# Two attention stages: exponentials transposed unweighed, the sums taken by a ones column, no unread products between the units

## The chip, the cores and the metric

The kernel runs on one core of one Trainium2 chip. The metric is the device time of one execution in microseconds (us), taken as the median of several runs. The profile is of one further execution.

## The reference

A tower of four layers. Each layer updates x (32 sequences of 64 tokens, 128 wide) by a gated cross-attention to the context ctx (32 sequences of 64 tokens, 96 wide), and then by a gated feed-forward part; three of these four parts choose among experts. The change touches the attention of layers 1 and 2. In both, 64 queries attend to 64 keys of the same sequence:

```
q = x' @ Wq     k = ctx' @ Wk     v = ctx'' @ Wv        # per sequence, split in heads
s = q . k / sqrt(d)                                     # layer 2: clipped to +-10000
p = exp(s - max(s)) / sum(exp(s - max(s)))
x = x + tanh(g) * ((p @ v, heads joined) @ Wo)          # layer 2: with biases
```

Layer 1 has 8 heads of d = 16 and layer-normed inputs, layer 2 has 16 heads of d = 8. All of it is float32.

## The kernel before, in words

Tokens stand on partitions: 2048 tokens are 16 tiles of 128. The attention of a layer goes over NG = 8 **groups** i of four sequences (GT = 256 tokens), and each group has UNITS = 4 **units** u. A unit of layer 1 is two heads of the four sequences, a unit of layer 2 four heads; `sub` is the number of 128-column pieces of its scores, 2 in layer 1 and 4 in layer 2. Each engine has its own program, written out by hand in the order in which the engine works; engines wait for each other by semaphores. The Python names are the same on all engines.

**TensorE** (`group`, near L1930) does for group i, in this order: for u = 0, 1, 2 the scores of (i, u) (`scores`, L1862), the transposes of the probabilities of unit (i-1, u+1) (`turn`, L1882, two or four matrices of 128x128) and the products of unit (i-1, u) with V (`values`, L1893); then scores(i, 3), `queries_keys(i+1)` (L1807, L1808), `turn(i, 0)`, values(i-1, 3), and the V rows of group i+1 (`value_rows`, L1839). Behind turn(i-1, 1) stands `project_out(i-2)` (L1924), the product of the attention outputs with Wo. Scores read 32 rows of the array. The keys are stored once for each of a unit's `sub` heads, with all other heads' rows masked to zero, so that one product gives several heads' scores. values has the V columns as the stationary matrix, 64 wide, and adds `sub` products into the rows of one 64x64 block; each head's numbers then stand in a strip of 32 rows.

`dense(bank, n)` (L1604) issues n products of a constant matrix with 256 columns in bf16 into a PSUM bank. Nobody reads their results. In the attention of layers 1 and 2, three of them stand in front of each turn and eight more in front of turn(i, 0); the first group has 12 in place of each missing turn and values, and 24 in place of the eight.

**VectorE** (`group`, near L965) does for each unit the maximum of the scores (`scores`, L883), in layer 2 the clip of the maximum (L887), the subtraction out of PSUM with the lower clip (L889) and a minimum with 0 over the whole unit (L891); in layer 1 the subtraction alone (L893). `inverse` (L899, L901) adds up the second halves of the sums and takes the reciprocal. `keys` (layer 1 L926 out of PSUM, layer 2 L921) writes the masked keys of group i+1, `add_group` (L948) adds the projected output of group i-2 to x, `group_statistics` (L962) takes the statistics of x for the norm that follows.

**ScalarE** (`group`, near L1480) does the exponentials (`expo`, L1414), the copies of the transposes out of PSUM (`probT`, L1418), the queries (L1435; in layer 2 also the keys with their bias, L1430), the copy of V into its padded layout (`values`, L1449), and `narrow` (L1468), four copies of 32x64 that bring a unit's output out of the 32-row strips into the 128x256 matrix that `project_out` reads.

**GpSimd** (`weigh_groups`) does the first halves of the sums (`total`, L504), the product of the exponentials with the reciprocals (`weigh`, L510), the staging of the context (`stage_context`, L498), and once a layer the memset of the padded V (L493).

PSUM banks in these stages: 0 and 1 scores, 2 and 3 transposes, 4 and 5 products with V, 6 queries and keys of the next group, 7 V rows and the projected output in turn. Since bank 7 serves two, `value_rows` waits for `x_added` and `project_out` for `v_ready`.

No DMA takes part in what the change touches. Layer 3's attention shares the Python functions, but keeps its order and its instructions.

## Time and profile before

Three runs took 1236.29 to 1243.92 us, median 1242.57.

| | before |
|---|---|
| profiled execution, its own time | 1233.29 us |
| its span | 1231.5 us |
| instructions | 23474 |
| mean granted clock of TensorE | 0.823 |
| TensorE products busy | 864.9 us (70%) |
| TensorE weight loads busy | 694.1 us (56%) |
| VectorE busy | 747.3 us (61%) |
| ScalarE busy | 489.7 us (40%) |
| GpSimd busy | 316.2 us (26%) |
| unread products, L1604, whole kernel | 482, 80.3 us |
| transposes, L1882, all layers | 320, 56.5 us |
| narrow copies, L1468 | 256, 52.1 us |

The profile is of one execution. Busy time is what the instructions of an engine took; products and weight loads of TensorE overlap, and matrix products are pipelined, so the times of rows that follow each other can overlap by a little. The granted clock says which share of 2.4 GHz the chip gave TensorE in a stretch: 1.00 is the full rate of 2.4 GHz, 0.50 is 1.2 GHz, and a value between them means that the stretch had some of each. A wait is time in which an engine stood idle, put down to the instruction that released it. In the trace, layer 1's attention runs to about 378 us, its groups behind the first from about 303 us, and layer 2's attention between about 505 and 642 us.

### The profile page before, as it was taken

Reading aid. Unit: us, or ns where it says so; the run is one execution under the profiler, and the core shown is the slowest. Engines: PE = TensorE matmul, PEld = TensorE weight load, DVE = VectorE, ACT = ScalarE, POOL = GpSimd, SP = SyncE. Lnnn points to the kernel's source line nnn. Section 1 sums busy time; section 2 is a strip of 40 time slices with the busy share of each in tenths; the row PEclk is TensorE's granted clock in tenths of the full one; section 3 lists DMA queues with packets and bytes.
Section 4 is the critical chain, followed back from the end, with each engine's and each line's share of the span. In section 5 each row is a group of like instructions: output and inputs, shape, how many; then the busy total and the mean of one; then the engine's idle time right before and its main releaser. Section 6 shows DMA issues by size and latency. Waiting matters only on the chain.

```text
span 1231.5 us, 23474 instructions
## 1 busy us (share of the span) xinstructions
PE 864.9 (70%) x8115; PEld 694.1 (56%) x8118; DVE 747.3 (61%) x1865; ACT 489.7 (40%) x1201; POOL 316.2 (26%) x402
## 2 busy tenths in 40 slices
PE   1335444059995683999976779983899999739881
PEld 1224221056774682566654679982677777529870
DVE  5867878963665335677657545646766566563334
ACT  1441427123774352355552433332343434315550
POOL 1000000001440572343430067740000000007771
PEclk9668677576997795787785789996999999958996
DMA  8300000005001118000000011118000000011114
GB/s 195 89 1 1 1 0 1 0 4 152 1 1 35 37 52 236 16 1 0 0 1 6 30 40 50 47 33 222 2 2 0 0 0 0 1 35 52 52 50 117
DMA packets 72966, 48.06 MB, mean 39 GB/s; under 512 B 19546, under 2 KB 65636, under 8 KB 72900
## 3 DMA queue, kind: packets, MB, share of 16 engines
q1 hardware_dynamic: 64484, 31.80, 9.8%
q0 software_dynamic: 6464, 13.25, 3.7%
q10 hardware_dynamic: 1952, 2.15, 0.6%
q8 instruction: 40, 0.66, 0.2%
q14 instruction: 26, 0.21, 0.1%
HBM read 33.74 MB, written 13.43 MB: 38 GB/s over the span
## 4 chain that ended last, share of the span: by engine, by line
PE 51%; DVE 28%; POOL 6%; issue 5%; ACT 5%; DMA 4%; DVEq 0%; ACTq 0%; POOLq 0%; SPq 0%; another core or an unknown queue 0%
PE ps L2062 7%; PE ps L2076 4%; PE ps L1604 4%; PE ps L1862 4%; PE ps L1924 3%; POOL rows_y L550 3%; PE ps L1616 3%; POOL arena L545 3%; PE ps L1828 2%; PE ps L1818 2%; PE ps L1882 2%; PE ps L1846 2%; PE ps L1907 2%; PE ps L1871 2%; DVE bst L574 2%
## 5 line engine op out<-in xcount | busy, mean ns | idle before, releaser
L545 POOL DMA_INDIRECT arena<-rows_x,row_in x101 | 99.5, 986 | 223.6 <-DVEq L1216 193.8
L2062 PE MATMUL ps<-arena 128*128 128x128 f32 x1120 | 148.0, 282 | 0.9 <-DVE arena L1165 0.9
L2062 PEld LDWEIGHTS ps<-arena 128*128 128x128 f32 x1120 | 138.0, 198 | 2.0 <-issue 0.8
L2076 PE MATMUL ps<-arena 128*128 x808 | 110.3, 280 | 8.8 <-DVE arena L1179 7.8
L550 POOL DMA_INDIRECT rows_y<-arena,row_out x101 | 105.2, 1042 | 41.6 <-issue 22.6
L1604 PE MATMUL ps<-q,onesb 128*128 128x256 bf16 x482 | 80.3, 315 | 48.5 <-DVEq L860 48.5
L2076 PEld LDWEIGHTS ps<-arena 128*128 128x128 f32 x808 | 98.9, 193 | 13.7 <-issue 13.4
L1165 DVE COPY arena<-arena 128x644 f32 (+1 forms) x101 | 61.4, 608 | 72.2 <-DVE arena L1179 31.1
L1616 PE MATMUL ps<-ident,xh 128*128 128x128 f32 x128 | 36.7, 441 | 86.8 <-DVE xh L606 71.0
L883 DVE TENSOR_REDUCE arena<-ps 128x8 f32<-128x512 f32 (+1 forms) x96 | 57.1, 595 | 64.5 <-PE ps L1862 58.8
L1604 PEld LDWEIGHTS ps<-q,onesb 128*128 128x128 bf16 x482 | 48.6, 111 | 79.7 <-DVEq L860 49.6
L1553 ACT ACTIVATE arena<-ps,arena 128x128 f32<-128x128 f32 x248 | 70.9, 369 | 43.3 <-PE ps L2062 43.3
L1418 ACT COPY arena<-ps 128x512 f32<-128x512 f32 (+1 forms) x96 | 49.4, 514 | 96.3 <-PE ps L1882 95.1
L1414 ACT ACTIVATE arena<-arena 128x512 f32<-128x512 f32 (+1 forms) x96 | 53.6, 558 | 68.4 <-DVE arena L893 46.0
L510 POOL TENSOR_TENSOR arena<-arena 128x256 f32<-128x256 f32 (+1 forms) x64 | 55.0, 859 | 99.8 <-DVE arena L901 99.8
L1616 PEld LDWEIGHTS ps<-ident,xh 128*128 128x128 f32 x128 | 22.8, 185 | 100.1 <-DVE xh L606 77.1
L1862 PE MATMUL ps<-arena 32*64 32x128 f32 (+1 forms) x512 | 66.6, 384 | 10.1 <-DVE arena L921 8.5
L486 POOL PARTITION_ALL_REDUCE amaxg<-amaxp x11 | 3.9, 354 | 230.3 <-DVE amaxp L613 230.3
L1179 DVE TENSOR_TENSOR arena<-ps,arena 128x128 f32<-128x128 f32 x62 | 18.0, 291 | 69.1 <-DMA rows_y<-arena,row_out 40.0
L1468 ACT COPY arena<-ps 32x64 f32<-32x64 f32 x256 | 52.1, 203 | 19.2 <-PE ps L1893 15.6
L1882 PE MATMUL ps<-ident,arena 128*128 128x128 f32 x320 | 56.5, 295 | 1.1 <-DVE arena L912 1.1
L536 POOL COPY arena<-ctxT 96x256 f32 x8 | 3.2, 398 | 192.6 <-PE ps L1846 166.7
(295 smaller groups left out, 1822.3 us busy)
## 6 DMA issues: line engine op xcount, KB each, us to landing
arena<-rows_y SPq DMA_DIRECT2D x20, 256.0 KB, 4.7
arena<-in_L_ffn_w SPq DMA_DIRECT2D x2, 2048.0 KB, 9.2
arena<-in_L_ffn_w SPq DMA_DIRECT2D x16, 256.0 KB, 6.9
rows_x<-xh SPq DMA_DIRECT2D x3, 1024.0 KB, 5.4
rows_x<-zero SPq DMA_DIRECT2D x1, 2560.0 KB, 11.0
arena<-in_L_ffn_gate_proj SPq DMA_DIRECT2D x8, 256.0 KB, 5.1
arena<-in_L_ffn_up_proj SPq DMA_DIRECT2D x8, 256.0 KB, 5.1
arena<-in_L_ffn_down_proj SPq DMA_DIRECT2D x1, 2048.0 KB, 10.0
```

Source lines behind the costliest of these rows:

```text
L510: g.tensor_tensor(p_, p_, rec, ALU.mult).then_inc(sem("prob"), 1)
L545: g.indirect_dma_start(xq[:, q % XS, :], None, rows_x, bass.IndirectOffsetOnAxis(row_in[:, q:q + 1], 0)).then_inc(sem(f"xq_loaded{q % XS}" ...
L550: g.indirect_dma_start(rows_y, bass.IndirectOffsetOnAxis(row_out[:, q:q + 1], 0), yq[:, q % YS, :], None).then_inc(sem(f"y_scattered{q % Y ...
L883: own(v.tensor_reduce(t["max"][:, u, 0:n], s_, AX.X, ALU.max))
L1165: v.tensor_copy(wst[:, s_ % 4, 0:WS[l]].unsqueeze(1), table(l)[:, bass.ds(e, 1), 0:WS[l]]).then_inc(sem("w_staged"), 1)
L1553: s.activation(hT[:, s_ % 2, f, :], ps[:, s_ % 2, P * f:P * f + P], fn, bias=b1[:, f:f + 1]).then_inc(sem("hidden_ready"), 1)
L1604: pe.matmul(ps[:, bank, 0:GT], onesb[:, :], q0[:, 0:GT], start=True, stop=True)
L1616: ins = pe.transpose(ps[0:w, c % 2, P * k:P * k + P], src[:, j, :], ident[:, :])
L1862: ins = pe.matmul(o.rearrange("p (h c s) -> p h c s", c=2, s=S)[:, :, c, :], t["q"][r:r + 32, 0, lo:lo + S], t["k"][r:r + 32, :, lo:lo + S ...
L1882: ins = pe.transpose(ps[:, 2 + u % 2, P * k:P * k + P], t["p"][:, u, P * k:P * k + P], ident[:, :])
L2062: ins = pe.matmul(ps[:, 2 * m + s_ % 2, P * f:P * f + P], wst[:, s_ % 4, lo:lo + P], xqT[:, s_ % 2, :], start=True, stop=True)
L2076: ins = pe.matmul(ps[:, 4 + s_ % 2, 0:P], hT[:, s_ % 2, f, :], w2[:, P * f:P * f + P], start=(f == 0), stop=(f == NF - 1))
```

## The change

- `values` takes the transposed exponentials as the stationary matrix and V as the streamed one. V holds for each head its 16 (8) columns and a column of ones, for each of the two sequences that share the partitions, the other sequence's rows being zero: 34 (18) streamed columns a product. The result stands in bank 4 for the whole group, with tokens on partitions, and beside each head's numbers stands the sum of its exponentials. Only the last unit signals.
- The exponentials are transposed without being weighed. In layer 1 `turn` waits for ScalarE's exponentials alone. In layer 2 GpSimd first takes the minimum with 1.0 over the unit (`cap`), which stands for VectorE's minimum with 0 before the exponential, now gone.
- VectorE's `divide(i-1)`, once a group behind `keys(i+1)` and the statistics, takes the reciprocal of the sums and multiplies the 128x256 outputs out of bank 4. `inverse` goes, as do GpSimd's half sums and weighing.
- TensorE's `outputs_T`, once a group, transposes the divided outputs (two of 128x128) into bank 5, ScalarE's `output_T` copies them to SBUF (in place of the sixteen `narrow` copies), and `project_out` writes to the upper half of bank 5. It stands one unit later than before. V has bank 7 to itself, and `value_rows` waits for `v_ready`.
- Of the unread products only the first group's 24 behind `queries_keys` and its 12 behind each of the first three scores stay (the latter stand in code that is not changed).

```diff
@@ -406,10 +406,9 @@
-    n, dh = NSUB[l], P // HEADS[l]
-    d["v"] = view(o, 8 * n * (64 + dh)).rearrange("p (b n) -> p b n", b=8)
-    d["v_own"] = d["v"].rearrange("p b (j x) -> p b j x", j=n)
-    d["v_all"] = view(o, 8 * n * (64 + dh))
+    heads, dh = HEADS[l], P // HEADS[l]
+    d["v"] = view(o, 4 * heads * (dh + 1)).rearrange("p (b c e) -> p b c e", b=2 * heads, c=2)
+    d["v_all"] = view(o, 4 * heads * (dh + 1))
...
@@ -419,7 +418,10 @@
 o += 256
+if l != 3:
+    d["o"], d["o_T"] = d["o"][:, 0:GT], d["o"][:, GT:2 * GT]
 d["max"], d["sum"], d["rec"] = (view(o + 32 * k, 32).rearrange("p (u n) -> p u n", u=4) for k in range(3))
+d["rec_heads"] = view(o + 64, 32)
...
@@ -486,43 +488,35 @@
-def weigh_groups(l, src):
+def stage_groups(l, src):
     t = att(l)
-    n = 4 if l == 1 else 8
-    w = n * S
-    g.memset(t["v_all"], 0.0).then_inc(sem("v_cleared"), 1)
+    dh = P // HEADS[l]
+    own(g.memset(t["v_all"], 0.0))
+    own.wait()
+    for c in range(2):
+        own(g.memset(t["v"][64 * c:64 * c + 64, :, c, dh:dh + 1], 1.0))
+    own.wait()
+    g.sem_inc(sem("v_cleared"), 1)
     def stage_context(i):
         g.wait_ge(sem(f"v_mm_{l}"), i + 1)
         cols = src[:, i * GT:i * GT + GT] if isinstance(i, int) else src[:, bass.ds(i * GT, GT)]
         g.tensor_copy(ctxs[:, :], cols).then_inc(sem("ctx_staged"), 1)
-    def total(i, u):
+    def cap(i, u):
         g.wait_ge(sem("s_exp"), UNITS * i + (UB[l] + u + 1))
-        p_ = t["p"][:, u, 0:w].rearrange("p (n s) -> p n s", s=S)
-        h_ = t["half"][:, u, 0:n, :]
-        g.tensor_tensor(h_, p_[:, :, 0:S // 2], p_[:, :, S // 2:S], ALU.add).then_inc(sem("half_ready"), 1)
-
-    def weigh(i, u):
-        g.wait_ge(sem("rec_ready"), UNITS * i + (UB[l] + u + 1))
-        p_ = t["p"][:, u, 0:w].rearrange("p (n s) -> p n s", s=S)
-        rec = t["rec"][:, u, 0:n].unsqueeze(2).to_broadcast([P, n, S])
-        g.tensor_tensor(p_, p_, rec, ALU.mult).then_inc(sem("prob"), 1)
-
-    def group(i, first=False):
-        if not first:
-            weigh(i - 1, 3)
-        total(i, 0)
-        for u in range(1, UNITS):
-            weigh(i, u - 1)
-            total(i, u)
-            if u == 1:
-                stage_context(i)
-
-    group(0, first=True)
+        g.sem_inc(sem("cap_waited"), 1)
+        g.tensor_scalar(t["p"][:, u, :], t["p"][:, u, :], 1.0, None, ALU.min).then_inc(sem("prob"), 1)
+
+    def group(i):
+        stage_context(i)
+        if l == 2:
+            for u in range(UNITS):
+                cap(i, u)
+
+    group(0)
     with g.Fori(1, NG) as i:
         group(i)
-    weigh(NG - 1, 3)
...
@@ -869,10 +863,13 @@
     n_k = 4 if l == 3 else NSUB[l]
-    steps = {"vec_own": UNITS * (2 if l == 1 else 4 if l == 2 else 3) + 2, f"k_ready_{l}": n_k, f"s_sub_{l}": UNITS,
-             f"x_added_{l}": 1}
+    heads, dh = HEADS[l], P // HEADS[l]
+    n_v = {1: UNITS + 3, 2: 2 * UNITS + 3, 3: 3 * UNITS + 2}[l]
+    steps = {"vec_own": n_v, f"k_ready_{l}": n_k, f"s_sub_{l}": UNITS, f"x_added_{l}": 1}
     if l == 3:
         steps["o_half_3"] = 4
+    else:
+        steps[f"o_ready_{l}"] = 1
...
@@ -886,19 +883,19 @@
             own.wait()
-            own(v.scalar_tensor_tensor(p_, s_, -CLAMP, top, ALU.max, ALU.subtract))
-            own.wait()
-            own(v.tensor_scalar(p_, p_, 0.0, None, ALU.min), f"s_sub_{l}")
+            own(v.scalar_tensor_tensor(p_, s_, -CLAMP, top, ALU.max, ALU.subtract), f"s_sub_{l}")
             return
         own(v.tensor_tensor(p_, s_, top, ALU.subtract), f"s_sub_{l}")
-    def inverse(i, u):
-
-        n = 2 * sub
-        v.wait_ge(sem("half_ready"), UNITS * i + (UB[l] + u + 1))
-        own(v.tensor_reduce(t["sum"][:, u, 0:n], t["half"][:, u, 0:n, :], AX.X, ALU.add))
-        own.wait()
-        v.reciprocal(t["rec"][:, u, 0:n], t["sum"][:, u, 0:n]).then_inc(sem("rec_ready"), 1)
+    def divide(i):
+
+        v.wait_ge(sem(f"av_mm_{l}"), i + 1)
+        av = ps[:, 4, 0:2 * heads * (dh + 1)].rearrange("p (h c e) -> p h c e", c=2, e=dh + 1)
+        rec = t["rec_heads"][:, 0:2 * heads].rearrange("p (h c) -> p h c", c=2)
+        own(v.reciprocal(rec, av[:, :, :, dh]))
+        own.wait()
+        own(v.tensor_tensor(t["o"].rearrange("p (c h d) -> p h c d", c=2, d=dh), av[:, :, :, 0:dh],
+                            rec.unsqueeze(3).to_broadcast([P, heads, 2, dh]), ALU.mult), f"o_ready_{l}")
...
@@ -945,7 +942,8 @@
         xg = x[:, 2 * i:2 * i + 2, :] if isinstance(i, int) else x[:, bass.ds(2 * i, 2), :]
-        own(v.scalar_tensor_tensor(xg, ps[:, 6 if l == 3 else 7, 0:GT].rearrange("p (j d) -> p j d", d=D), gates[:, l:l + 1],
+        at = ps[:, 6, 0:GT] if l == 3 else ps[:, 5, GT:2 * GT]
+        own(v.scalar_tensor_tensor(xg, at.rearrange("p (j d) -> p j d", d=D), gates[:, l:l + 1],
...
@@ -967,22 +965,19 @@
             scores(i, 0)
-            if not first:
-                inverse(i - 1, 3)
             scores(i, 1)
-            inverse(i, 0)
             if first and l == 2:
                 add_offset()
+            scores(i, 2)
             if older:
                 add_group(i - 2)
-            scores(i, 2)
-            inverse(i, 1)
-            if older:
-                group_statistics(i - 2)
             scores(i, 3)
             if more:
                 keys(i + 1)
-            inverse(i, 2)
+            if older:
+                group_statistics(i - 2)
+            if not first:
+                divide(i - 1)
...
@@ -1446,8 +1441,7 @@
             r = slice(64 * c, 64 * c + 64)
-            ins = s.copy(t["v_own"][r, :, :, 32 * c:32 * c + dh],
-                         ps[r, 7, 0:GT].rearrange("p (b j d) -> p b j d", b=8, d=dh))
+            ins = s.copy(t["v"][r, :, c, 0:dh], ps[r, 7, 0:GT].rearrange("p (b d) -> p b d", d=dh))
...
@@ -1459,14 +1453,11 @@
-    def narrow(i, u):
-
-        if l == 3:
-            return
-        s.wait_ge(sem(f"av_mm_{l}"), UNITS * i + (u + 1))
-        for b in range(4):
-            ins = s.copy(t["o"][32 * u:32 * u + 32, S * b:S * b + S], ps[32 * b:32 * b + 32, 4 + u % 2, 0:S])
-        ins.then_inc(sem(f"o_other_{l}"), 1)
+    def output_T(i):
+
+        s.wait_ge(sem(f"o_T_mm_{l}"), i + 1)
+        s.copy(t["o_T"].rearrange("p (h c s) -> p c h s", h=2, c=2),
+               ps[:, 5, 0:GT].rearrange("p (c h s) -> p c h s", c=2, h=2)).then_inc(sem(f"o_T_ready_{l}"), 1)
...
@@ -1488,19 +1479,17 @@
                 probT(i - 1, u + 1)
-                narrow(i - 1, u)
             expo(i, u)
+            if u == 0 and (not isinstance(i, int) or i > 1):
+                output_T(i - 2)
         if more:
             queries(i + 1)
         probT(i, 0)
-        if not first:
-            narrow(i - 1, 3)
         expo(i, 3)
         values(i)
     if l != 3:
         s.wait_ge(sem("v_cleared"), l)
-        s.sem_inc(sem(f"o_other_{l}"), 2)
...
@@ -1510,13 +1499,15 @@
     group(0, True, first=True)
-    with s.Fori(1, NG - 1) as i:
+    group(1, True)
+    with s.Fori(2, NG - 1) as i:
         group(i, True)
     group(NG - 1, False)
-    for u in range(1, UNITS):
+    probT(NG - 1, 1)
+    output_T(NG - 2)
+    for u in range(2, UNITS):
         probT(NG - 1, u)
-        narrow(NG - 1, u - 1)
-    narrow(NG - 1, 3)
+    output_T(NG - 1)
...
@@ -1833,7 +1824,8 @@
         if l != 3:
-            pe.wait_ge(sem(f"x_added_{l}"), i if not isinstance(i, int) else max(i, 1))
+            if not (isinstance(i, int) and i == 0):
+                pe.wait_ge(sem(f"v_ready_{l}"), i)
...
@@ -1875,9 +1867,12 @@
-        if l != 3:
-            dense(2 + u % 2, 3)
-        pe.wait_ge(sem("prob"), UNITS * i + (UB[l] + u + 1))
+        if l == 1:
+            pe.wait_ge(sem("s_exp"), UNITS * i + (u + 1))
+        elif l == 2:
+            pe.wait_ge(sem("prob"), UNITS * i + (u + 1))
+        else:
+            pe.wait_ge(sem("prob"), UNITS * i + (UB[3] - UB[2] + u + 1))
...
@@ -1885,15 +1880,19 @@
         if l != 3:
-
-
-            pe.wait_ge(sem(f"o_other_{l}"), UNITS * i + (u + 1))
+            if u == 0:
+                pe.wait_ge(sem(f"v_ready_{l}"), i + 1)
+                if not (isinstance(i, int) and i == 0):
+                    pe.wait_ge(sem(f"o_ready_{l}"), i)
             for k in range(sub):
+                lo = 2 * (d + 1) * (sub * u + k)
                 for hh in range(2):
-                    ins = pe.matmul(ps[64 * hh:64 * hh + 64, 4 + u % 2, 0:S],
-                                    t["v"][:, 4 * hh + u, 64 * k:64 * k + 64],
-                                    t["pt"][:, u % 2, k, S * hh:S * hh + S], start=(k == 0), stop=(k == sub - 1))
-            ins.then_inc(sem(f"av_mm_{l}"), 1)
+                    ins = pe.matmul(ps[64 * hh:64 * hh + 64, 4, lo:lo + 2 * (d + 1)],
+                                    t["pt"][:, u % 2, k, S * hh:S * hh + S],
+                                    t["v"][:, HEADS[l] * hh + sub * u + k, :, :].rearrange("p c e -> p (c e)"),
+                                    start=True, stop=True)
+            if u == UNITS - 1:
+                ins.then_inc(sem(f"av_mm_{l}"), 1)
...
@@ -1908,18 +1907,25 @@
+    def outputs_T(i):
+
+        pe.wait_ge(sem(f"o_ready_{l}"), i + 1)
+        pe.wait_ge(sem(f"x_added_{l}"), i + 1)
+        for c in range(2):
+            ins = pe.transpose(ps[:, 5, P * c:P * c + P], t["o"][:, P * c:P * c + P], ident[:, :])
+        ins.then_inc(sem(f"o_T_mm_{l}"), 1)
+
     def project_out(i):
         if l != 3:
-            pe.wait_ge(sem(f"o_other_{l}"), UNITS * i + 6)
-            pe.wait_ge(sem(f"v_ready_{l}"), i + 2 if not (isinstance(i, int) and i == NG - 1) else NG)
+            pe.wait_ge(sem(f"o_T_ready_{l}"), i + 1)
         else:
             pe.wait_ge(sem(f"o_half_{l}"), 4 * i + 4)
             pe.wait_ge(sem(f"o_other_{l}"), 4 * i + 4)
         for hh in range(2):
-            o = ps[:, 6 if l == 3 else 7, P * hh:P * hh + P]
+            o = ps[:, 6, P * hh:P * hh + P] if l == 3 else ps[:, 5, GT + P * hh:GT + P * hh + P]
             n = WIN[l] // P
             for k in range(n):
-                lt = t["o"][:, P * hh:P * hh + P] if l != 3 else \
+                lt = t["o_T"][:, P * hh:P * hh + P] if l != 3 else \
...
@@ -1931,16 +1937,18 @@
                     continue
+                older = not isinstance(i, int) or i > 1
+                if u == 0 and older:
+                    outputs_T(i - 2)
                 turn(i - 1, u + 1)
-                if u == 0:
-                    if not isinstance(i, int) or i > 1:
-                        project_out(i - 2)
-                    pe.wait_ge(sem(f"v_ready_{l}"), i)
+                if u == 1 and older:
+                    project_out(i - 2)
                 values(i - 1, u)
             scores(i, 3)
             if more:
                 queries_keys(i + 1)
-            dense(2, 24 if first else 8)
+            if first:
+                dense(2, 24)
...
@@ -1991,14 +1999,14 @@
     if l != 3:
+        outputs_T(NG - 2)
         for u in range(1, UNITS):
             turn(NG - 1, u)
-            if u == 1:
+            if u == 2:
                 project_out(NG - 2)
-                pe.wait_ge(sem(f"v_ready_{l}"), NG)
             values(NG - 1, u - 1)
         values(NG - 1, 3)
-        pe.wait_ge(sem(f"x_added_{l}"), NG)
+        outputs_T(NG - 1)
```

## Rows read from the trace of the kernel before

**Rows 1.** Windows view, by groups: stretch and length in us, busy us of the engines.

```profile
303.00:367.80 64.80, 62.55 (x690) 47.51 (x689) 42.33 (x134) 48.74 (x178) 29.91 (x59) 1.00 0.00 1
514.70:528.10 13.40, 12.54 (x141) 8.87 (x141) 11.53 (x27) 10.23 (x30) 6.87 (x9) 1.00 0.00 1
528.10:544.50 16.40, 14.52 (x146) 10.77 (x146) 13.62 (x32) 10.16 (x31) 7.29 (x9) 0.90 0.01 2
544.50:565.20 20.70, 20.70 (x144) 13.78 (x144) 12.73 (x33) 8.10 (x25) 8.39 (x10) 0.59 0.00 0
565.20:580.40 15.20, 13.18 (x145) 9.39 (x145) 13.02 (x30) 11.07 (x33) 6.24 (x8) 1.00 0.00 0
580.40:602.80 22.40, 22.40 (x146) 14.77 (x146) 12.50 (x33) 8.19 (x25) 8.39 (x10) 0.54 0.00 0
602.80:617.50 14.70, 13.23 (x147) 9.39 (x147) 12.47 (x30) 11.04 (x33) 6.28 (x8) 1.00 0.00 0
```

Behind the length stand the products and the weight loads of TensorE, VectorE, ScalarE and GpSimd, each with its count of instructions; then the granted clock, DMA's share and GB/s.

**Rows 2.** Timeline, layer 1, TensorE: start, us, line, operation, tiles, count, [idle before <-releaser].

```profile
323.55 0.68 PE L1924 MATMUL ps<-wo,arena 128*128 128x128 f32 x4 [0.37 <-ACT arena L1449]
...
327.78 0.65 PE L1862 MATMUL ps<-arena 32*64 32x128 f32 x8
328.36 0.70 PE L1807 MATMUL ps<-xnT,wq 128*128 x2
...
329.33 1.36 PE L1604 MATMUL ps<-q,onesb 128*128 128x256 bf16 x11
330.53 0.38 PE L1882 MATMUL ps<-ident,arena 128*128 128x128 f32 x2
330.84 0.45 PE L1893 MATMUL ps<-arena 128*64 128x64 f32 x8
331.23 0.71 PE L1839 MATMUL ps<-wv,arena 96*128 96x128 f32 x4
```

**Rows 3.** Timeline of layer 1, VectorE, around the keys of one group.

```profile
328.58 0.54 DVE L962 BATCH_NORM_STATS2 bst<-x  x2
...
329.48 0.42 DVE L893 TENSOR_TENSOR arena<-ps,arena 128x256 f32<-128x256 f32 x1
329.94 0.88 DVE L926 TENSOR_SCALAR arena<-ps,headmask 128x256 f32<-128x256 f32 x2
331.04 0.18 DVE L901 RECIPROCAL arena<-arena 128x4 f32<-128x4 f32 x1
```

**Rows 4.** Timeline of layer 2, TensorE, two groups at a low clock.

```profile
550.81 1.06 PE L1882 MATMUL ps<-ident,arena 128*128 128x128 f32 x4
551.80 1.12 PE L1893 MATMUL ps<-arena 128*64 128x64 f32 x16
...
554.76 0.82 PE L1604 MATMUL ps<-q,onesb 128*128 128x256 bf16 x3
...
559.32 1.22 PE L1807 MATMUL ps<-xnT,wq 128*128 x2
...
561.18 2.43 PE L1604 MATMUL ps<-q,onesb 128*128 128x256 bf16 x11
...
580.40 1.97 PE L1862 MATMUL ps<-arena 32*64 32x256 f32 x8 [2.02 <-DVE arena L921]
```

**Rows 5.** Windows view, columns as in Rows 1: a seam of layer 2; a stretch of layer 3.

```profile
525.90:529.20 3.30, 2.43 (x30) 1.70 (x30) 2.57 (x8) 2.76 (x8) 0.98 (x2) 1.00 0.00 0
...
1058.20:1068.40 10.20, 5.42 (x123) 4.72 (x120) 4.87 (x11) 3.65 (x8) 0.00 (x0) 1.00 0.01 2
```

**Rows 6.** Windows view of L2007 alone: products, weight loads, clock, DMA share, GB/s.

```profile
1080.00:1082.10 2.10, 2.10 (x19) 2.10 (x20) 1.00 0.95 280
1082.30:1084.90 2.60, 2.60 (x13) 2.58 (x13) 0.50 0.49 146
```

**Rows 7.** Timeline of ScalarE at layer 1's end; group view, 514.7 to 641.9 us.

```profile
376.24 1.72 ACT L1468 COPY arena<-ps 32x64 f32<-32x64 f32 x8
...
L510 POOL TENSOR_TENSOR arena<-arena 128x512 f32<-128x512 f32 x30 | 31.3, 1043 | 63.5 <-DVE arena L901 63.5
```

4 lines of the change are left out of this document (2 added, 2 removed).

## The prediction, made before the changed kernel was run

> **What bounds it now.** The windows view, cut at the starts of the groups of layers 1 and 2, comes first, because the change touches nothing else. Layer 1 runs with TensorE busy 62.55 of 64.80 us at clock 1.00 [rows 1]. Its timeline shows one group of 10.0 us as TensorE work almost end to end, with one wait, 0.37 us ahead of `project_out` [rows 2]. Layer 2 differs from group to group: 15.2 and 14.7 us where the clock reads 1.00, with VectorE busy about 13, but 20.7 and 22.4 us where it reads 0.59 and 0.54 and TensorE never idles [rows 1]. At the full rate (2.4 GHz) VectorE bounds layer 2, at half of it (1.2 GHz) TensorE does. So two things count: TensorE's work per group, and which rate it gets.
>
> **What TensorE loses and gains, at the full rate.** Layer 1 per group: eleven of the unread products take 1.20 us from 329.33 to 330.53 [rows 2], so the twenty that go are 2.2 us. The wait for V before `project_out` goes too (0.4 with its issue), since V has bank 7 to itself. Two transposes of the divided output come, as many as in one turn of layer 1: 0.31. The products with V stay at 0.39 us for eight [rows 2]. They now stream 34 or 18 columns, not 64, but load as many stationary ones, and the nearest row with few streamed columns is the router's product with 8: 19 in 2.10 us at the full rate, 13 in 2.60 at half [rows 6], 0.11 and 0.20 us each, about what a 128-column transpose of the same load takes (half of 0.31 here; a quarter of the 0.99 between 550.81 and 551.80 at half rate [rows 4]). So I take no saving; the upper bound is all that falls with the columns, about half, 0.2 us a unit. The Trainium skill (TensorE: Matmul & The Clock Gate, Back-to-back issue gap) lets small products follow each other every 25 ns or so; an estimate by that is 0.2 us a unit of layer 1, and it would give some 10 us back over both layers. The row speaks against it.
>
> The parts of a layer-1 group are then four scores at 0.58, four turns at 0.31, four products at 0.39, queries and keys 0.97, V rows 0.64, projection 0.61 and the new transposes 0.31: 7.65 us [rows 2]; where a row's follower isn't shown, this is its time less the 0.07 by which rows overlap, as 0.65 is 0.58 from 327.78 to 328.36.
>
> **New waits at the seam of two groups.** From the start of queries and keys, 328.36, to the end of the two masked keys, 329.94 + 0.88, are 2.46 us [rows 2, 3]. TensorE used to fill them with the unread products; left are 0.97 + 0.31 + 0.39 + 0.64 = 2.31, so it waits 0.2 for the first scores. Behind the keys VectorE has the statistics (0.54), a reciprocal (0.18, here of more elements) and the division of 128x256 out of PSUM, priced by the subtraction of that shape, 0.42 [rows 3]; with gaps 1.3. TensorE has only the scores (0.58) ahead of `outputs_T`, which needs the division: 0.7 of wait. Behind it are queued a turn, products that need the same division, and the next scores; VectorE idles for those. Full-rate group: 7.65 + 0.2 + 0.7 = **8.6 against 10.0**.
>
> Layer 2 at the full rate: scores 1.90 at half rate (1.97 at 580.40, less the overlap [rows 4]) make 1.0, turns 0.5, products 0.6 (1.05 at half rate, and the loads don't shrink): 4 x 2.1 + 0.97 + 0.64 + 0.61 + 0.31 = 10.9. Its keys take one more pass of ScalarE and four masks; the wait lies between layer 1's 0.2 and the 2.02 that the row at 580.40 shows [rows 4], behind a VectorE that now has less in front. I take 0.9, nearer to layer 1's chain plus a ScalarE pass and two masks, and 0.4 for the division (scores are longer). **12.3 against 15.** VectorE's load falls by the clamp, the sums and reciprocals, more than the division adds, so it no longer bounds. GpSimd's new minimum over 128x512 is not in the trace: at most the 1.04 of its two-operand product over that size [rows 7], at least near nothing; four of them in 12 us, each with a group of lead, are hidden, except in front of the last turn, where at most 1 us comes on the path. ScalarE loses sixteen narrow copies a group (eight are 1.72 us [rows 7]) and gets one copy; it bounded only the ending.
>
> **At half rate.** Halves of layer 2's rows for layer 1 (half the columns and matrices): scores 0.95, turn 0.5, products 0.53; queries and keys 561.18 - 559.32 = 1.86 [rows 4]; V rows, projection and transposes scaled by 1.86/0.97 from [rows 2]: 1.2, 1.2, 0.5. Layer 1: 4 x 1.98 + 4.8 = **12.7 us** a group; layer 2: 4 x (1.90 + 0.99 + 1.05) + 4.8 = **20.6**. The waits at the seam vanish there: TensorE is behind the other engines.
>
> **Which rate.** The unread products are what the clock hangs on. In [rows 5] TensorE is busy 2.43 of 3.30 us, much of it scores that use 32 rows of the array, with one gap of 0.9; the clock falls right behind (0.90 over the group from 528.1, and 0.59 over the next [rows 1]). The group from 544.5 to 565.2 has TensorE busy all of its 20.70 us, with three unread products a unit, at clock 0.59; the next, behind the run of eleven from 561.18, has 1.00 [rows 1, 4]. Never idling is not enough: in the router's product TensorE is busy 2.10 of 2.10 at clock 1.00 and right after 2.60 of 2.60 at 0.50 [rows 6]. What these stretches lack is wide streaming. The change removes exactly that, and makes the products with V nearly as narrow as the router's. At the seam of the new order stand V rows, a gap, scores on 32 rows, a second gap and two transposes: thinner than the stretch in [rows 5]. So I expect the fall at the first or second seam of each layer, and no return in it, as its strongest remaining run is queries, keys and one turn, without the eleven behind them. The Trainium skill (the same page, Why this matters for your kernels) asks only that no long idle gap stand between bursts. By that rule gaps of 0.2 to 0.9 us would keep the full rate everywhere; that is rival D. Rows 5 and 6 differ from it: the clock fell with a gap of 0.9 and with none.
>
> **The sum, likeliest case A.** Layer 1, seven groups behind the first: 1.5 at 8.6 and 5.5 at 12.7 against 70: +12.8. Its ending loses the copies (1.7) and two steps of sum and weighing, gains the division and transposes: -2.2. Layer 2, groups 1 to 6: 102.8 us now, from 514.7 to 617.5 [rows 1]; then 1.5 x 12.3 + 4.5 x 20.6 = 111.2, +8.4; group 7 and the ending at half rate +3. Three unread products behind each first group's 24: -0.6. In all **+21 us**. Memset and the first groups (their products stay, and TensorE or DMA bounds them) are nothing. The profiled execution took 1233.3 us (span 1231.5), so it would read 1254; the median of the runs shown is 9 higher. Part of that may be layer 2's share of half-rate groups, which the new kernel no longer varies, so I take the middle of 1254 and 1264: **1260**.
>
> **Rivals.**
> - B: layer 1 keeps the full rate, layer 2 falls. For it: layer 1 never fell from 303 to 367.8 [rows 1], and its gaps are short. Layer 1 then gives 7 x -1.4 - 2.2 = -12, so the sum is about -1: 1241.
> - C: the clock falls and returns, as layer 2 does now, half of the groups at each rate: layer 1 7 x 0.65 - 2.2 = +2.4, layer 2 6 x 16.4 - 102.8 - 1 = -5.4, and -0.6: about -4, 1239. For it: queries, keys, turn and V rows stand together and may be enough. Against it: [rows 4].
> - D, the other side: the full rate holds in both. Layer 1 -12; layer 2 6 x (12.3 - 17.1) = -29, group 7 and ending -5; -0.6: **-47, 1196**. Place: both loops; it decides from where the new seam keeps the clock. For it: layer 3 has no unread products and stays at 1.00 from 1058.2 to 1068.4 with TensorE busy 5.42 of 10.20 us [rows 5]. Against it: that stretch has no 32-row scores, and layer 2's fell at a denser one.
> - E: beyond A, the division delays VectorE and GpSimd's minimum its small clamp, so that the seam costs 1 us more a group: +14 more at most, 1274.
> - That the products with V don't get cheaper is already in A; if they halve, A is 10 lower.
>
> **Chances.** A 0.50, B 0.17, C 0.15, D 0.13, E 0.05. A difference of 1% (12.4 us) is about what measuring this kernel can tell. Of A, 0.40 is above 1255, and all of E: slower 0.45. Faster is D and the low edge of C: 0.16. The rest, B, C and A's low edge, 0.39. The range leaves out D and the edges: from C's and B's low side, 1226, to E's with A's upper bound, 1278. A's own range is 1247 to 1272.
>
> **What would show it.** Right: clock near 0.5 in most of both loops of the new profile, groups of about 12.7 and 20.6 us, TensorE hardly idle; products with V at unchanged spacing. In the full-rate stretches, TensorE waiting for the keys and for the division, 0.2 to 0.9 each. Wrong: clock 1.00 across the seams (D), or a return behind queries and keys (C); layer 2 still bound by VectorE at the full rate; turns waiting for GpSimd's minimum.

## The result and the profile after

The changed kernel takes 1274.0 us (median of 10 runs, 1267.9 to 1276.1) against 1240.0 (10 runs, 1223.2 to 1243.9) before: a ratio of 1.032, 95% interval 1.028 to 1.036. I had forecast slower, 1260, in a range up to 1278. The sign came out, and so did the half rate in both loops. The size didn't: measured is 34 us, and by the profiled executions 37.7, where my sum had 21.

The page of the changed kernel, with the granted clock in 40 slices of the span:

```profile
span 1269.2 us, 22344 instructions
...
PE 918.1 (72%) x7843; PEld 730.7 (58%) x7846; DVE 710.9 (56%) x1737; ACT 442.0 (35%) x961; POOL 271.1 (21%) x310
...
PEclk9658776577555696755556679995999999868996
```

TensorE has 272 products fewer and is busy 53 us longer, while VectorE, ScalarE and GpSimd are busy for less. The windows view by groups says where (columns as in [rows 1]; first, second, third and last group of layer 1 with its ending, then the second and third of layer 2):

```profile
285.30:297.90 12.60, 12.56 (x102) 9.57 (x102) 4.27 (x10) 1.94 (x6) 0.00 (x0) 0.86 0.97 193
297.90:306.80 8.90, 8.78 (x81) 6.29 (x80) 4.87 (x12) 4.43 (x13) 0.40 (x1) 0.76 0.01 3
306.80:320.00 13.20, 13.20 (x87) 9.71 (x86) 5.25 (x14) 4.22 (x12) 0.40 (x1) 0.50 0.01 1
...
372.90:391.50 18.60, 17.22 (x133) 12.91 (x132) 6.98 (x20) 7.18 (x19) 0.40 (x1) 0.59 0.01 1
...
524.30:540.10 15.80, 15.80 (x122) 10.48 (x122) 8.42 (x18) 6.83 (x14) 7.52 (x7) 0.61 0.00 1
540.10:560.00 19.90, 19.90 (x129) 13.22 (x128) 8.48 (x20) 6.54 (x13) 6.25 (x6) 0.50 0.00 1
```

The clock falls in the second group of each layer. From the third on it reads 0.50, and TensorE has no idle time: 13.2 and 19.9 us a group, five times each. Before, layer 1 had 10.0 at clock 1.00 and layer 2 changed between 15 and 22 [rows 1]. One group of layer 1 on TensorE's timeline answers to [rows 2]:

```profile
320.03 1.12 PE L1854 MATMUL ps<-arena 32*64 32x128 f32 x8
321.08 0.69 PE L1915 MATMUL ps<-ident,arena 128*128 128x128 f32 x2
321.56 0.63 PE L1877 MATMUL ps<-ident,arena 128*128 128x128 f32 x2
322.12 0.65 PE L1890 MATMUL ps<-arena 128*64 128x34 f32 x8
...
324.23 1.06 PE L1930 MATMUL ps<-wo,arena 128*128 128x128 f32 x4
...
329.08 1.22 PE L1798 MATMUL ps<-xnT,wq 128*128 x2
330.09 1.06 PE L1799 MATMUL ps<-ctxnT,wk 96*128 x2
```

At half rate the scores take 1.05 us to their follower (0.58 at the full rate before), the products with V 0.58 (0.39), though they stream 34 columns and not 64. At the very end the division's wait stands open:

```profile
390.05 0.44 PE L1915 MATMUL ps<-ident,arena 128*128 128x128 f32 x2 [0.82 <-DVE arena L897]
390.94 0.96 PE L1930 MATMUL ps<-wo,arena 128*128 128x128 f32 x4 [0.46 <-ACT arena L1459]
```

### The profile page after: what moved, and what is told of

It reads as the page before. It is cut to its first block, busy times and chain, and to the rows that moved or that the text cites. A ratio compares the mean times of both kernels' runs of the same rounds, so it can differ in the third digit from the quotient of the medians.

```text
span 1269.2 us, 22344 instructions
## 1 busy us (share of the span) xinstructions
PE 918.1 (72%) x7843; PEld 730.7 (58%) x7846; DVE 710.9 (56%) x1737; ACT 442.0 (35%) x961; POOL 271.1 (21%) x310
## 4 chain that ended last, share of the span: by engine, by line
PE 58%; DVE 23%; POOL 7%; issue 4%; ACT 4%; DMA 3%; ACTq 0%; DVEq 0%; POOLq 0%; SPq 0%; another core or an unknown queue 0%
PE ps L2070 7%; PE ps L1854 7%; PE ps L1877 5%; PE ps L2084 4%; PE ps L1890 4%; POOL rows_y L544 4%; PE ps L1930 4%; PE ps L1607 3%; POOL arena L539 3%; PE ps L1809 3%; PE ps L1819 2%; PE ps L1906 2%; PE ps L1838 2%; PE ps L1863 2%; DVE bst L568 2%
## 5 line engine op out<-in xcount | busy, mean ns | idle before, releaser
L2084 PEld LDWEIGHTS ps<-arena 128*128 128x128 f32 x808 | 98.6, 192 | 12.6 <-issue 12.2
L1854 PE MATMUL ps<-arena 32*64 32x128 f32 (+1 forms) x512 | 91.5, 500 | 4.0 <-DVE arena L918 2.3
L1877 PE MATMUL ps<-ident,arena 128*128 128x128 f32 x320 | 75.2, 365 | 1.1 <-DVE arena L909 1.1
L509 POOL TENSOR_SCALAR arena<-arena 128x512 f32<-128x512 f32 x32 | 47.6, 1488 | 105.6 <-ACT arena L1409 88.6
L1877 PEld LDWEIGHTS ps<-ident,arena 128*128 128x128 f32 x320 | 48.8, 184 | 23.3 <-issue 13.8
L1595 PE MATMUL ps<-q,onesb 128*128 128x256 bf16 x178 | 25.5, 300 | 48.5 <-DVEq L854 48.5
L1854 PEld LDWEIGHTS ps<-arena 32*64 32x64 f32 x512 | 43.7, 198 | 23.6 <-issue 20.7
L1890 PEld LDWEIGHTS ps<-arena 128*64 128x64 f32 x768 | 44.9, 214 | 18.6 <-issue 16.8
## 6 DMA issues: line engine op xcount, KB each, us to landing
arena<-in_L_ffn_down_proj SPq DMA_DIRECT2D x1, 2048.0 KB, 10.9
```

The lines of the kernel that those rows point to most:

```text
L1854: ins = pe.matmul(o.rearrange("p (h c s) -> p h c s", c=2, s=S)[:, :, c, :], t["q"][r:r + 32, 0, lo:lo + S], t["k"][r:r + 32, :, lo:lo + S ...
L1877: ins = pe.transpose(ps[:, 2 + u % 2, P * k:P * k + P], t["p"][:, u, P * k:P * k + P], ident[:, :])
L1890: ins = pe.matmul(ps[64 * hh:64 * hh + 64, 4, lo:lo + 2 * (d + 1)], t["pt"][:, u % 2, k, S * hh:S * hh + S], t["v"][:, HEADS[l] * hh + sub ...
L2084: ins = pe.matmul(ps[:, 4 + s_ % 2, 0:P], hT[:, s_ % 2, f, :], w2[:, P * f:P * f + P], start=(f == 0), stop=(f == NF - 1))
```

## Experiments

The theory: the rate in these loops hangs on how widely TensorE's array streams, so without the unread products the clock falls and stays down. The rivals: the new waits at the seam of two groups bring it down (structure, or gaps), or the unread products' place matters and not their width. In what follows, products "at the seam" stand in front of turn(i, 0), the place of the eight in the kernel before, and a layer's attention is timed from its first scores to its last product with Wo.

**All unread products put back into the changed kernel.**

```diff
 def turn(i, u):
+    if l != 3:
+        dense(2 + u % 2, 3)
...
-            if first:
-                dense(2, 24)
+            dense(2, 24 if first else 8)
             turn(i, 0)
```

> The changed kernel with all unread products of the kernel before put back (3 in front of each turn, 8 in front of turn(i, 0)), so that the rest of the change stands alone. Clock theory (the unread products carry the full rate): layer 1 stays at clock 1.00, a group takes 7.65 + 2.2 = 9.9 us instead of 13.2, and the first wait of the seam is filled; layer 2 changes between the rates as before, its groups about 13 us at the full rate and 24 at half of it. About 1240 us in all, the time of the kernel before within 10. Rival, structure (the fall comes from the new waits for the keys and the division, and the unread products only stood where they did no harm): the clock falls in both loops all the same and each group is longer by 20 x 0.22 = 4.4 us at half rate, together about 1320.

Measured: 1202.2 us, ratio 0.972 (0.966 to 0.979) to the kernel before. A group of layer 1 and one of layer 2:

```profile
325.70:335.30 9.60, 9.60 (x109) 7.59 (x108) 5.83 (x16) 4.16 (x12) 0.40 (x1) 1.00 0.00 0
...
551.60:564.60 13.00, 13.00 (x147) 9.59 (x146) 9.37 (x22) 6.61 (x14) 6.28 (x5) 1.00 0.00 0
```

Clock 1.00 in every group behind the first, in layer 2 too, where I had expected changes as before. The change with the unread products back is 3% faster than the kernel before, where I had expected its time; the structure rival (1320) is out.

**The kernel before without its unread products** (the two `dense` calls of turn and seam taken out, the first group's left).

> The kernel before without the unread products between its units (those of the first group stay), the rest of the change left out. Clock theory: the clock falls in both loops and stays at 0.5; a group of layer 1 takes 12.7 to 13.2 us, of layer 2 about 20; 1265 to 1280 us in all, about what the whole change takes. Structure theory: layer 1 keeps 1.00 and loses up to 2.2 us a group, 8 a group, 1225 in all.

Measured: 1258.7 us, ratio 1.020 (1.013 to 1.026) between the times of the two theories. Third, fourth and fifth group of layer 1, then two that follow each other in layer 2:

```profile
311.80:320.60 8.80, 7.68 (x86) 5.61 (x87) 6.67 (x22) 7.50 (x29) 4.55 (x9) 1.00 0.01 3
320.60:332.90 12.30, 11.98 (x84) 8.35 (x84) 6.88 (x23) 7.56 (x28) 4.87 (x10) 0.58 0.00 0
332.90:345.90 13.00, 13.00 (x85) 9.30 (x84) 6.70 (x21) 7.45 (x28) 4.60 (x10) 0.50 0.00 0
...
561.60:576.10 14.50, 10.96 (x127) 7.57 (x126) 12.78 (x30) 10.52 (x31) 6.96 (x9) 0.97 0.00 0
576.10:595.80 19.70, 19.70 (x124) 12.89 (x124) 12.48 (x33) 8.53 (x27) 7.45 (x10) 0.50 0.00 0
```

Layer 1 is as forecast: full for two groups, then 0.50 for good, its attention 105.7 us against 94.6 with them and 106.2 under the change. So there taking the unread products out costs as much in the old structure (11.1 us) as the whole change does (11.6). Layer 2 isn't: it falls and comes back every second group and takes 142.4 us, less than before (146.5) and 18 less than under the change (160.3). My expectation for it was wrong: without unread products the old structure still finds its way back to the full rate, and the changed one doesn't. Something else in the change keeps layer 2 down.

**Only the seam's eight put back, only the turns' three put back.**

> The changed kernel with only the 8 unread products in front of turn(i, 0) put back. Clock theory: the seam was the thinnest stretch before, so layer 1 holds 1.00 or changes between the rates, 9.0 us a group at the full rate; layer 2 stays mostly at half rate, 21.7 a group there; 1245 to 1275. Structure theory: clock 0.5 throughout, 13.2 + 1.8 = 15 us a group of layer 1, 21.7 of layer 2, 1296.

> The changed kernel with only the 3 unread products in front of each turn put back, none added at the seam. Clock theory: the seam, with its two waits, stays the thinnest stretch and the clock falls there; at half rate there is too little to bring it back, so a group takes 13.2 + 12 x 0.22 = 15.8 us in layer 1, 22.6 in layer 2, about 1305 in all. If it holds 1.00 in layer 1 instead (9.0 us a group), the turns' products do the work and not the seam's, about 1245. Structure theory: 1305 as well.

Measured: 1194.9 us (0.970, 0.963 to 0.978) and 1216.3 (0.984, 0.977 to 0.991). With the seam's eight, the second and fifth group of layer 1, and the second and seventh of layer 2:

```profile
296.20:305.70 9.50, 9.38 (x91) 6.71 (x90) 4.69 (x12) 4.40 (x13) 0.39 (x1) 0.82 0.01 3
...
322.50:330.80 8.30, 8.30 (x95) 6.39 (x94) 5.68 (x16) 4.35 (x12) 0.40 (x1) 1.00 0.00 0
...
493.20:507.50 14.30, 14.30 (x131) 9.57 (x130) 8.90 (x18) 7.00 (x14) 6.28 (x5) 0.76 0.01 1
...
558.00:569.80 11.80, 11.80 (x135) 8.48 (x134) 9.00 (x23) 6.63 (x14) 6.30 (x5) 1.00 0.00 0
```

Both kernels beat my expectations (1245 at the least for each). In layer 1 the clock falls in the second group with the eight too, from 300.6 to 304.4 us, but comes back and stays. In layer 2 it falls three times, in the second, third and fourth group, and then holds 1.00 until the last 1.5 us. The turns' twelve held layer 1 as well (9.3 us a group), against the likelier of my two expectations, and layer 2 up to its fifth group, then come two of 21.6 and 21.7. So no single place is needed. The seam's eight fill a wait that is there anyway (a group of layer 1 takes 8.4 us with them), the turns' twelve come on top of it (0.54 us of TensorE's 9.3 are still idle).

**Narrow products in the same place.** Eight at the seam, in number, streamed columns and time as above, but on 32 rows and 32 columns of the array; and on 32 rows and 128 columns.

```diff
+def narrow_fill(bank, n):
+    for _ in range(n):
+        pe.matmul(ps[0:32, bank, 0:GT], onesb[0:32, 0:32], q0[0:32, 0:GT], start=True, stop=True)
...
 if first:
     dense(2, 24)
+else:
+    narrow_fill(2, 8)
 turn(i, 0)
```

> The changed kernel with 8 unread products in front of turn(i, 0), as in the run with the seam's products alone put back, but each uses 32 rows and 32 columns of the array instead of 128 and 128; number, streamed columns and so the busy time stay. Theory of wide streaming (what carries the rate is how much of the array streams, not that TensorE is busy): the clock falls as in the changed kernel and stays at 0.5, a group of layer 1 takes 13.2 + 8 x 0.2 = 14.9 us, of layer 2 21.6, together 1290 to 1300. Rival, gaps (the rate hangs on TensorE having no idle time at the seam): layer 1 keeps 1.00 at 8.4 us a group and the kernel takes 1195, as with the wide ones.

> As the run with narrow products at the seam, but they use 32 rows and all 128 columns of the array, which is four times the width of those and a quarter of the full ones. Theory of wide streaming: a quarter of eight is two products' worth, less than the four that held layer 1; the clock falls in both layers and stays, 15.2 us a group of layer 1, about 1295. If only the columns count, layer 1 holds 1.00 at 8.4 us a group, about 1200.

Measured: 1300.6 us (1.053, 1.040 to 1.067), and 1301.0 in a single run. First the windows view and the timeline with 32 x 32, then the windows view with 32 rows:

```profile
352.40:367.60 15.20, 15.20 (x95) 10.53 (x94) 5.88 (x15) 4.21 (x12) 0.40 (x1) 0.50 0.00 0
...
619.90:641.90 22.00, 22.00 (x137) 14.12 (x136) 9.07 (x21) 6.53 (x13) 6.33 (x6) 0.50 0.00 0
```

```profile
333.00 1.89 PE L1600 MATMUL ps<-q,onesb 32*32 32x256 bf16 x8
```

```profile
337.40:352.60 15.20, 15.20 (x95) 10.54 (x94) 5.88 (x15) 4.21 (x12) 0.40 (x1) 0.50 0.00 0
```

In both the clock falls in the second group of each layer, as in the changed kernel, and stays at 0.50; each group is longer by what the products take. With all 128 columns in use, a quarter of the rows does as little as a sixteenth of the array. Between these and the run at 1194.9 only the width differs, so idle time at the seam isn't what decides. The Trainium skill (TensorE: Matmul & The Clock Gate, Why this matters for your kernels) asks for no long idle gap between bursts. These runs have none and stay at 0.50, so here that alone isn't enough.

**Four at the seam in layer 1 and twelve in layer 2; eight at both and one in front of each turn of layer 2; eight in layer 1 alone.**

> The changed kernel with 4 unread products at the seam in layer 1 and 12 in layer 2. Theory of wide streaming: in layer 1 four are on the edge; if they carry the rate, a group takes 7.65 + 0.44 + a wait of some 0.4 = 8.5 us, no less than with eight, which fill a wait that is there anyway; if not, the clock falls and a group takes 14.1. In layer 2 twelve hold the rate from the start, 11.8 + 0.4 = 12.2 us a group against 17.2, 14.3, 13.5, 13.5, 11.8 with eight: about 8 us less there. 1187 if both hold, about 1225 if layer 1 falls.

> The changed kernel with 8 unread products at the seam of both layers and, in layer 2 only, 1 in front of each turn. Theory of wide streaming: layer 1 as with the seam's alone (8.4 us a group); layer 2, 12 products a group spread over it, holds 1.00 from its second group to the end, at 11.8 + 0.44 = 12.2 us, where eight at the seam gave 14.3, 13.5, 13.5 in groups 1 to 3 and twelve at the seam fell for 3.4 us in four of them; attention of layer 2 about 109 us against 113, 1190 in all. If where they stand doesn't matter, layer 2 dips as with twelve at the seam, about 120 us, 1205 in all.

> The changed kernel with the 8 unread products at the seam of layer 1 alone, layer 2 as changed. If each loop has its rate from its own work, layer 1 takes 8.4 us a group as in the run with both, layer 2 19.9 at half rate as in the changed kernel; about 1240. Rival (layer 2 falls because it comes late or cold out of what layer 1 leaves): layer 2 has more groups at the full rate than the changed kernel has.

Measured: 1208.6 us (0.980, 0.966 to 0.994), 1191.9 (0.961, 0.952 to 0.969), and 1234.2 in a single run. A group of each layer with four and twelve, then layer 2's second and fourth with eight and one a turn:

```profile
338.30:346.70 8.40, 7.97 (x92) 6.05 (x90) 5.75 (x16) 4.33 (x12) 0.40 (x1) 1.00 0.00 0
...
538.00:551.90 13.90, 13.90 (x139) 9.78 (x138) 9.36 (x23) 6.64 (x14) 6.29 (x5) 0.88 0.00 0
```

```profile
487.90:505.60 17.70, 17.70 (x134) 11.91 (x134) 8.13 (x18) 6.80 (x14) 6.66 (x7) 0.61 0.00 1
...
517.70:529.80 12.10, 12.10 (x139) 8.82 (x138) 9.48 (x22) 6.59 (x14) 6.28 (x5) 1.00 0.00 0
```

Four hold layer 1 at the same 8.4 us as eight: TensorE waits for 0.43 instead. Twelve at layer 2's seam, which I had expected to hold from the start, fell in its second group and dipped again in each from the fifth on; eight at the seam and four in front of the turns fell in the second too and held from the third on. That is one profile of each, and the falls come at other places in each kernel, so that spreading them is what helps isn't shown. With eight in layer 1 alone, layer 1 took 77.6 us and layer 2 160.2, as under the change (160.3): the full rate in layer 1 does nothing for layer 2.

**Products with V that stream 64 columns again**, no unread product behind the first group. The columns behind a product's own are written over by the next one.

```diff
-ins = pe.matmul(ps[64 * hh:64 * hh + 64, 4, lo:lo + 2 * (d + 1)],
-                t["pt"][:, u % 2, k, S * hh:S * hh + S],
-                t["v"][:, HEADS[l] * hh + sub * u + k, :, :].rearrange("p c e -> p (c e)"),
+at = 2 * (d + 1) * (HEADS[l] * hh + sub * u + k)
+n = min(64, 4 * HEADS[l] * (d + 1) - at)
+ins = pe.matmul(ps[64 * hh:64 * hh + 64, 4, lo:lo + n],
+                t["pt"][:, u % 2, k, S * hh:S * hh + S], t["v_all"][:, at:at + n],
                 start=True, stop=True)
```

> The changed kernel, without unread products behind the first group, but each product with V streams 64 columns instead of 34 or 18 (the columns behind its own are written over by the next product, and not read). Theory of wide streaming: the kernel before without its unread products still came back to the full rate every second group of layer 2 (14.5 and 19.7 us), and its only wider work there are products with V of 64 streamed columns; with them layer 2 here comes back too, groups of about 13 and 20 to 21 us, its attention 130 to 145 us instead of 160, the kernel about 1250. Layer 1, where the kernel before fell for good without the unread products, stays at half rate, 13.4 us a group. Rival: something else of the old order or of its waits brings the rate back there; then layer 2 stays at clock 0.50, 20 to 20.5 us a group, about 1277.

Measured: 1214.2 us in a single run, 19 below the 1233.3 of the kernel before on the same chip (its seven runs took 1221.7 to 1240.8). Layer 1's third to fifth group and layer 2's fourth:

```profile
305.00:313.00 8.00, 7.77 (x88) 5.76 (x89) 5.11 (x13) 4.34 (x13) 0.40 (x2) 1.00 0.01 2
313.00:325.30 12.30, 11.74 (x86) 8.51 (x86) 6.42 (x18) 4.06 (x12) 0.33 (x1) 0.62 0.00 0
325.30:338.70 13.40, 13.40 (x87) 9.72 (x86) 5.76 (x16) 4.21 (x12) 0.40 (x1) 0.50 0.00 0
...
540.10:552.10 12.00, 11.20 (x126) 7.82 (x126) 9.51 (x21) 6.42 (x14) 6.30 (x6) 1.00 0.00 0
```

More than I expected: layer 2 never falls behind its first group and its attention takes 105.5 us, 54.8 less than under the change, from nothing but the streamed columns of one kind of product. It has idle gaps (11.20 us busy of 12.00) and keeps 1.00, where the changed kernel has none and stays at 0.50. Layer 1 holds the full rate some 13 us longer (to 315.9 and not 302.5) and then falls for good. Since this kernel runs its seams at the full rate with nothing in them, its timeline shows the waits that I had to price blind:

```profile
312.98 0.65 PE L1854 MATMUL ps<-arena 32*64 32x128 f32 x8 [0.23 <-DVE arena L923]
314.19 0.44 PE L1916 MATMUL ps<-ident,arena 128*128 128x128 f32 x2 [0.56 <-DVE arena L897]
...
540.15 1.08 PE L1854 MATMUL ps<-arena 32*64 32x256 f32 x8 [0.54 <-DVE arena L918]
541.47 0.44 PE L1916 MATMUL ps<-ident,arena 128*128 128x128 f32 x2 [0.23 <-DVE arena L897]
542.27 0.69 PE L1892 MATMUL ps<-arena 128*64 128x64 f32 x16
```

**Both: wide products with V and the seam's eight.**

> The same with the 8 unread products at the seam of both layers put back. At the full rate the products with V go from 0.355 to 0.39 us for eight, 8.6 us a group of layer 1, 12.0 of layer 2; if the wider streaming helps the rate, layer 2 holds 1.00 from its second or third group, without the 14.3, 13.5 and 13.5 of the run with the seam's products alone, and its attention takes about 110 us; 1192 in all. Rival: no help, 113 to 115 us there, 1197.

Measured: 1183.5 us (1180.7 to 1189.4), ratio 0.963 (0.953 to 0.973), the shortest time; the ratio of eight and one a turn (0.961) is the same within the intervals. The clock is 1.00 in every group behind the first, and layer 2's attention takes 105.3 us. The fifth group of layer 1 and the sixth of layer 2:

```profile
320.30:328.80 8.50, 8.50 (x97) 6.47 (x96) 5.81 (x16) 4.36 (x12) 0.40 (x1) 1.00 0.00 0
...
538.50:550.50 12.00, 12.00 (x137) 8.50 (x136) 9.53 (x23) 6.63 (x13) 6.28 (x5) 1.00 0.00 0
```

**What varies without a change.** Both kernels profiled again, and the kernel before with 16 products at layer 2's seam.

> The kernel before, unchanged, profiled once more, to see what varies between executions of the same code. In the profiles compared so far layer 3's attention, which the change does not touch, took 223.4 us before and 230 to 234 in the five others. If that is chance of where the clock falls, this run has 225 to 234 there too, and other groups of layer 2 at half rate than the first profile; if it is something that the change does to layer 3, it has 223 again.

> The changed kernel, unchanged, profiled once more. If layer 3's attention varies by chance of the clock, it takes 225 to 234 us here, as the second profile of the kernel before took 227 where the first took 223; layers 1 and 2 repeat their 13.2 and 19.9 us a group, since TensorE bounds them at a constant rate. If the change does something to layer 3, it takes 230 again.

> The kernel before with 16 unread products in front of turn(i, 0) in layer 2 instead of 8. If layer 2 of the kernel before is slow by the clock alone, it now holds 1.00 at 14 to 15 us a group, its attention takes about 127 us instead of 145, and the kernel about 1222: then two thirds of what the structure with its unread products back gains over the kernel before is clock. If its waits for VectorE keep it falling, it takes 1240 or more.

Measured: 1235.3, 1275.5 and 1225.4 us, one run each. The kernel before had other groups of layer 2 at half rate the second time, the fifth and seventh (20.8 and 22.4 us) and not the fourth and sixth; the changed one repeated its groups (13.2 and 19.9 us). Layer 3's attention, from the offset to the transposes of the norm behind it, in the windows view: the two profiles of the kernel before, the two of the changed one, the run with the seam's eight, and the run with wide products and the seam's eight.

```profile
855.60:1079.00 223.40, 209.69 (x2769) 163.73 (x2768) 140.64 (x284) 88.05 (x168) 2.86 (x8) 0.99 0.01 1
```

```profile
854.30:1081.70 227.40, 213.66 (x2768) 166.94 (x2767) 140.73 (x284) 87.68 (x168) 2.79 (x7) 0.97 0.01 1
```

```profile
887.50:1117.60 230.10, 215.81 (x2767) 168.96 (x2767) 140.59 (x284) 88.01 (x168) 2.79 (x7) 0.96 0.01 1
```

```profile
887.60:1119.50 231.90, 217.61 (x2767) 170.94 (x2767) 140.70 (x284) 88.36 (x168) 2.79 (x8) 0.95 0.01 1
```

```profile
807.10:1039.10 232.00, 217.71 (x2767) 171.10 (x2767) 140.57 (x284) 88.30 (x168) 2.78 (x7) 0.95 0.01 1
```

```profile
797.10:1025.10 228.00, 213.71 (x2768) 167.63 (x2768) 140.62 (x284) 88.40 (x168) 2.83 (x8) 0.97 0.01 1
```

The same instructions take 223 to 232 us here, the longer the lower the granted clock (0.99 to 0.95). The half rate of the attention ahead isn't needed for it: the fifth kernel has layer 2 at 1.00 from its fifth group to its last 1.5 us and takes 232, and the one with all unread products back has it at 1.00 to the end and takes 233.9. The kernel before without unread products had 231.7, so the new structure isn't needed either. What places a run in this spread stays open.

The kernel before with 16 products gives layer 2 groups of this kind:

```profile
560.10:574.80 14.70, 13.84 (x152) 10.19 (x153) 13.36 (x32) 9.58 (x29) 7.24 (x9) 1.00 0.00 0
```

Its attention takes 130.9 us in layer 2 where the two profiles of the kernel before have 146.5 and 144.6, so some 14 to 16 us were to be had by keeping the clock, without the rest of the change. At the full rate, then, the new structure with eight unread products at the seam takes a group of layer 2 from 14.7 to 11.8 and one of layer 1 from 10.0 to 8.4.

## Why the prediction was right in sign and wrong in size

**Right.** Case A as a state: the fall in each layer's second group (forecast: at the first or second seam), half rate from the third group to the seventh, TensorE without idle time in those groups. The full-rate parts: TensorE's work of a layer-1 group, 7.65, is 7.77 in the kernel with wide products; the waits for keys and division, forecast 0.2 and 0.7 in layer 1 and 0.9 and 0.4 in layer 2, measure 0.23, 0.56, 0.54 and 0.23. With both waits a group of layer 1 would take 7.77 + 0.23 + 0.56 = 8.56 us, the 8.6 of the forecast (that kernel's clock fell before a whole one was through), and one of layer 2 measures 12.0 where it had 12.3. The wait for the keys can be longer where VectorE is late: 0.66 in the kernel before without its unread products:

```profile
320.56 0.65 PE L1862 MATMUL ps<-arena 32*64 32x128 f32 x8 [0.66 <-DVE arena L926]
```

**"No saving" in the products with V** was nearly right: at the full rate they take 0.355 us for eight against 0.39 with 64 columns, 0.58 for sixteen against 0.61. The row of the router's product that I set against the Trainium skill (the page named above, Back-to-back issue gap) was no good neighbour, though: 0.58 / 16 is 36 ns a product, between the page's 25 and that row's 110. The page's estimate, 0.2 us a unit, would still have been too short by nearly half.

**The step that failed: all that lies outside the two loops of groups was put at nothing.** The forecast set out from "the change touches nothing else" and called the first groups "nothing". By profiled executions the measured 37.7 are 11.6 in layer 1's attention, 13.8 in layer 2's, and 12.3 outside both; the sum had 10.3, 11.1 and nothing. So of the 16 us that the sum missed, 12 are in the term that it didn't have. In parts:
- Ahead of layer 1's attention +1.4, between the two attentions +0.6, in layer 2's feed-forward part +4.4, in layer 3's attention +6.7, in the rest -0.8.
- Between the two, the norm and router behind layer 1 do start at half rate and take 2.2 us longer (18.3 against 16.1; 15.8 where layer 1 ended at the full rate), but the feed-forward part behind them makes most of it good.
- Layer 3's 6.7 lie within the spread shown above, of which 4.0 is between two profiles of the kernel before.
- The feed-forward part took 198.9 and 200.1 us in the two profiles of the kernel before and 203.3 in both of the changed one, but also 203.0 with the seam's eight, where the attention ahead has the full rate from its fifth group to its last 1.5 us, and 200.4 with all unread products back.

Is any of it the change's own? Outside the two attentions, the four profiles of kernels with the old structure took 992 to 1005 us, the twelve with the new one 997 to 1009, and one that ran layer 2 at half rate like the changed kernel (eight in layer 1 alone) was the lowest of those. The medians differ by 34.0 us, of which the attentions have 25.4 by the first pair of profiles and 27 by the second. So some 7 to 9 us outside seem to be more than one execution's chance, but which instructions they come from, and why, stays open.

**Wrong within the loops, where errors cancelled.** That the sum came within 1.3 us in layer 1 and 2.7 in layer 2 is partly luck:
- I had 1.5 groups at the full rate in each layer; the clock fell 4.6 us into layer 1's second group and 3.5 us into layer 2's. Half-rate groups of layer 1 were 13.2 and not 12.7: halving layer 2's rows made scores 0.95 where they take 1.05, and a full-rate row doubled (1.16) would have missed by as much on the other side. Layer 2's were 19.9 and not 20.6. The six groups behind the first give +16.0 in layer 1 (my +10.1) and +12.6 in layer 2 (my +8.4).
- The last group and the ending: +2.0 in layer 1 where the sum has 2.7 - 2.2 = +0.5, since I priced the ending at the full rate and the stretch ran at 0.59; +5.2 in layer 2 for my +3.
- The first groups, "nothing" but for 0.3 each: -6.4 and -4.0. Layer 1's takes 12.5 to 12.9 us in every kernel with the new structure and 18.7 to 19.0 in every one with the old, for the same products, because the clock returns earlier in it (at 288.9 us and not 300.5). Why is open. Layer 2's takes 19.3 to 19.7 with the old structure, but anything from 14.7 to 19.5 with the new one, so its -4.0 is in part chance.
- GpSimd's minimum was bounded by 1.04 us from above. It takes 1.49, so the bound was none. TensorE has no idle time in these groups, so it costs nothing here:

```profile
564.78 1.49 POOL L509 TENSOR_SCALAR arena<-arena 128x512 f32<-128x512 f32 x1 [3.68 <-ACT arena L1409]
```

- A slip: layer 2's full-rate group is 10.9 + 0.9 + 0.4 = 12.2, not 12.3.

**Wrong: what the clock hangs on in layer 2.** I named the unread products, and the narrower products with V beside them ("nearly as narrow as the router's") without a weight. In layer 1 leaving out the unread products is enough (105.7 us without them in the kernel before, 106.2 under the change; wide products with V alone don't hold it). In layer 2 it takes both: the kernel before loses nothing without unread products, and of the changed kernel's 160.3 us either the unread products (113.5 with all of them back) or 64 streamed columns (105.5) take off 47 and 55. The forecast's number didn't suffer, since the change does both at once; that is luck. By the prediction's reading the kernel with wide products with V and no unread ones would have lost as much in layer 2, and its one run took 1214.2 us, less than the kernel before.

**Wrong: the median.** From 1254 and 1264 I took the middle, guessing that part of the 9 us between the median and the profile before came from layer 2's changing groups. Two profiles of the kernel before differ by 2 us, its timed runs by 20. Adding the sum to the median would have given 1264.

## What to carry to other kernels

Work that nobody reads can be what keeps TensorE's clock, and so can columns streamed through a product that needs fewer: before narrowing a product or dropping one, look at the granted clock of the stretch, not only at its busy time, and try the structure with and without them. Here the same change was 3% slower without, and 4% faster (3.7%) with eight unread products of full width in a wait that is there anyway and 64 streamed columns instead of 34 and 18. And before trusting a sum to a few microseconds, profile the untouched kernel twice: code outside the two attentions took between 992 and 1005 us in four profiles of the old structure.
